# A transformer layer on one core: set-up work moved to ScalarE and its queue, and another order of the last steps

### What is the reference?

```python
def attention(x):
    Q, K, V = proj(Wq, bq), proj(Wk, bk), proj(Wv, bv)      # 16 heads of 8
    Q, K = rotate(Q), rotate(K)                             # cos * even - sin * odd, odd set to 0
    scores = where(causal, Q @ K.T / sqrt(8), -1e10)
    return softmax(scores) @ V @ Wo.T + bo

x = layernorm(x + attention(x))
y_fb = gelu(x @ fw1 + fb1) @ fw2 + fb2                      # dense block
y = 0
for e in range(8):
    keep, overflow = the first CAP eligible tokens of expert e, the others
    y[overflow] = y_fb[overflow]
    y[keep] += (gelu(x[keep] @ W1[e] + b1[e]) @ W2[e] + b2[e]) * score[keep, e]
out = layernorm(x + y)
```

### What does the change do?

In the opening, the four loads of weights and biases come ahead of the angle tables, and `ident_bf` is loaded with them. The eight copies that reorder the biases move from VectorE to ScalarE. The constant rows of `KM[0]` are no longer made by two GpSimd instructions on 32 x 4096 elements: VectorE adds two slices of the identity to a small tile `picks`, and ScalarE copies it out to the 32 x 4096 elements and issues the three transfers that carry the rows to the other key tiles. The other constants are issued after the biases. Of the first sequence's eight reads of the stacked parts, four are issued by ScalarE after its `middle_part`. The constants for the second part of the kernel and the clearing of `y_dram` are issued by ScalarE at the end of steps 1 to 6 and no longer by SyncE. In the tail, the residuals of the dense batches 14 and 15 come ahead of the last two batches of kept rows, on VectorE, GpSimd and ScalarE.

```diff
@@ -401,9 +403,8 @@
 
 
         heads_loaded = [probs[:, i, 0:P] for i in range(2)]
-        FIRST = 16 * 5
-        const_loads = [(wv, "wv"), (ident_bf, "ident_bf"),
-                       (mask_neg, "mask_neg"), (wo, "wo"), (wr, "wr")]
+        FIRST = 16 * 6
+        const_loads = [(wv, "wv"), (mask_neg, "mask_neg"), (wo, "wo"), (wr, "wr")]
         CONSTS = 16 * (len(const_loads) + QB + 1)
 
         def v1_slots(tile):
@@ -462,56 +463,29 @@
                 sp.dma_start(x_in[f.mod][:, :, :],
                              x_dram[bass.ds(f.n, 1)].rearrange("o p s d -> p (o s) d")).then_inc(x_in_dma[f.par], 16)
 
-            def moe_load(dst, name):
-                flat = dst[tuple(slice(None) for _ in dst.shape)]
-                if name == "token_no":
-                    flat = val_parts[:, 0:3, :].rearrange("p v k -> p (v k)")
-                elif len(dst.shape) == 3:
-                    flat = flat.rearrange("p a b -> p (a b)")
-                sp.dma_start(flat, consts[name]).then_inc(moe_in, 16)
-
-            def clear_rows(n):
-                rows = slice(n * CLEAR_ROWS * P, (n + 1) * CLEAR_ROWS * P)
-                sp.dma_start(y_dram[rows, :].rearrange("(p c) d -> p (c d)", p=P), zeros[:, :]).then_inc(y_zero, 16)
-
-            def later_loads(n):
-
-                if n == 1:
-                    sp.dma_start(fb2[:, :], ins["L0_ffn_fb2"].partition_broadcast(P)).then_inc(moe_in, 16)
-                    sp.dma_start(b2[:, :, :], ins["L0_ffn_b2"].partition_broadcast(P)).then_inc(moe_in, 16)
-                elif n < 6:
-                    for dst, name in moe_loads[n - 2::4]:
-                        moe_load(dst, name)
-                    clear_rows(n - 2)
-
             load_x(seq(0))
+            for half, name in enumerate(("even", "odd")):
+                sp.dma_start(heads_loaded[half], consts[f"wqk_{name}"]).then_inc(first_in, 16)
+                sp.dma_start(bias_rows[:, half, :], consts[f"b_{name}"].rearrange("p o -> o p")).then_inc(first_in, 16)
+            load([(ident, "ident"), (ident_bf, "ident_bf")], first_in)
             for half, name in enumerate(("cos", "sin")):
                 angles = consts[name][0:2 * GROUPS * ROT].rearrange("x (o t) -> x o t", o=1)
                 sp.dma_start(table_dram[half].rearrange("(x j) t -> x j t", j=JT),
                              angles.to_broadcast([2 * GROUPS * ROT, JT, T])).then_inc(tables_out, 16)
-            load([(ident, "ident")], first_in)
-            for half, name in enumerate(("even", "odd")):
-                sp.dma_start(heads_loaded[half], consts[f"wqk_{name}"]).then_inc(first_in, 16)
-                sp.dma_start(bias_rows[:, half, :], consts[f"b_{name}"].rearrange("p o -> o p")).then_inc(first_in, 16)
             sp.wait_ge(tables_out, 32)
             for half, table in enumerate((cos, sin)):
                 sp.dma_start(table[:, :], table_dram[half]).then_inc(tables_in, 16)
-            load(const_loads, const_in)
             sp.wait_ge(bias_set, 8)
             for half, bias in enumerate((b_even, b_odd)):
                 sp.dma_start(bias[:, :], bias_rows[:, 2 + half, :].rearrange("o (p u) -> o p u", u=1)).then_inc(bias_in, 16)
+            sp.wait_ge(cleared, 3)
+            for i in range(2):
+                sp.dma_start(stack_dram[i, len(Q_PARTS):, 0, 0:JT * ROT, :],
+                             zeros_bf[0:SHIFT_ROWS * JT, 0:T]).then_inc(spare_rows, 16)
+            load(const_loads, const_in)
             for s in range(QB):
                 sp.dma_start(bv[:, s, :], consts["bv"].partition_broadcast(P)).then_inc(const_in, 16)
             sp.dma_start(bo[:, :], ins["L0_attn_bo"].partition_broadcast(P)).then_inc(const_in, 16)
-            sp.wait_ge(cleared, 7)
-            for i in range(2):
-                sp.dma_start(stack_dram[i, len(Q_PARTS):, 0, 0:JT * ROT, :],
-                             zeros_bf[0:SHIFT_ROWS * JT, 0:T]).then_inc(spare_rows, 16)
-            sp.wait_ge(km_cleared, RING)
-            sp.wait_ge(km_picks, 2)
-            for i in range(1, RING):
-                sp.dma_start(KM[i][USED_ROWS:SLOT, :, :, :].rearrange("p g j t -> p (g j t)"),
-                             KM[0][USED_ROWS:SLOT, :, :, :].rearrange("p g j t -> p (g j t)")).then_inc(km_rows_in, 16)
 
             def write_parts(f, ready, side, pairs, part, count):
 
@@ -530,6 +504,9 @@
                 if g_first == 0:
                     sp.wait_ge(stack_out[f.par], f.half * 16 * PART_WRITES + 16 * PART_WRITES)
                     if f.least == 0:
+                        sp.wait_ge(cleared, 7)
+                        sp.wait_ge(km_cleared, RING)
+                        sp.wait_ge(km_picks, 1)
                         sp.wait_ge(spare_rows, 32)
                     if f.least >= RING:
                         sp.wait_ge(s_ps, f.n * TILES - 3 * TILES)
@@ -570,10 +547,6 @@
                 sp.wait_ge(x1_sb, z.n * QB + QB)
                 sp.dma_start(x1_seq[bass.ds(z.n, 1)].rearrange("o p s d -> p (o s) d"),
                              x1[z.par][:, :, :]).then_inc(x1_dma[z.par], 16)
-
-            def constants(f):
-                if 1 <= f.least < 6:
-                    later_loads(f.least)
 
             def step(q):
                 each(q, 0, load_next)
@@ -586,8 +559,9 @@
                 each(q, 2, store_shift)
                 each(q, 0, read_stacks, 0, 1)
                 each(q, 2, read_shift)
-                each(q, 0, read_stacks, 1, GROUPS)
-                each(q, 0, constants)
+                each(q, 0, read_stacks, 1, 2)
+                if q[0] is None or q[0].least > 0:
+                    each(q, 0, read_stacks, 2, GROUPS)
 
             pipeline(sp, step)
 
@@ -1062,6 +1036,40 @@
 
         @block.scalar
         def _(act):
+            def moe_load(dst, name):
+                flat = dst[tuple(slice(None) for _ in dst.shape)]
+                if name == "token_no":
+                    flat = val_parts[:, 0:3, :].rearrange("p v k -> p (v k)")
+                elif len(dst.shape) == 3:
+                    flat = flat.rearrange("p a b -> p (a b)")
+                act.dma_start(flat, consts[name]).then_inc(moe_in, 16)
+
+            def clear_rows(n):
+                rows = slice(n * CLEAR_ROWS * P, (n + 1) * CLEAR_ROWS * P)
+                act.dma_start(y_dram[rows, :].rearrange("(p c) d -> p (c d)", p=P), zeros[:, :]).then_inc(y_zero, 16)
+
+            def first_stacks():
+
+                act.wait_ge(stack_out[0], 16 * PART_WRITES)
+                for g in range(2, GROUPS):
+                    for side in range(2):
+                        to = (QS[0], KM[0][:, g, :, :])[side][g * SLOT:g * SLOT + USED_ROWS, :, :]
+                        heads = stack_dram[0, 0:USED_ROWS // ROT, side, g * JT * ROT:(g + 1) * JT * ROT, :]
+                        act.dma_start(to.rearrange("p j t -> p (j t)"), heads.rearrange("r (i j) t -> r i (j t)", j=JT)
+                                      ).then_inc(stack_in[0], 16)
+
+            def constants(f):
+
+                if f.least == 1:
+                    act.dma_start(fb2[:, :], ins["L0_ffn_fb2"].partition_broadcast(P)).then_inc(moe_in, 16)
+                    act.dma_start(b2[:, :, :], ins["L0_ffn_b2"].partition_broadcast(P)).then_inc(moe_in, 16)
+                if 1 <= f.least < 4:
+                    for dst, name in moe_loads[f.least - 1::3]:
+                        moe_load(dst, name)
+                if 3 <= f.least < 7:
+                    act.wait_ge(cleared, 3)
+                    clear_rows(f.least - 3)
+
             def exps(b, *tiles):
                 for i in tiles:
                     if b.least >= 1 and i % 3 == 0:
@@ -1143,6 +1151,8 @@
                 if q[3] is None and q[4] is not None:
                     gelu(0, 1)
                 each(q, 0, middle_part)
+                if q[0] is not None and q[0].least == 0:
+                    first_stacks()
                 each(q, 3, exps, 3)
                 each(q, 5, layer_norm, 1)
                 each(q, 3, exps, 4, 5)
@@ -1155,6 +1165,24 @@
                 if q[3] is None and q[4] is not None:
                     gelu(0, 2, 3)
                 each(q, 3, exps, 9, 10)
+                each(q, 0, constants)
+
+            act.wait_ge(first_in, FIRST)
+            for half in range(2):
+                by_row = bias_rows[:, 2 + half, :].rearrange("p (s g i u v) -> p s u g i v", s=2, g=GROUPS, u=2, v=2)
+                by_head = bias_rows[:, half, :].rearrange("p (s u g v i) -> p s u g i v", s=2, u=2, g=GROUPS, v=2)
+                for side in range(2):
+                    for upper in range(2):
+                        act.copy(by_row[:, side, upper], by_head[:, side, upper]).then_inc(bias_set, 1)
+            act.wait_ge(picks_sb, 1)
+            act.wait_ge(km_cleared, 1)
+            act.copy(KM[0][0:SLOT, :, :, :].rearrange("p g j t -> p g (j t)"),
```

(34 more changed lines are left out.)

### Where does the old version spend its time?

One profiled execution on the slowest core, in us unless ns is written; L12 is line 12 of the kernel. 1 busy time (PEld: TensorE's weight loads), 2 busy tenths in 40 slices (PEclk: granted clock), 3 DMA queues, 4 the chain that ended last, 5 costly groups with the idle time before them and its releaser, 6 DMA issues. The chain is left out here.

```text
span 705.1 us, 20953 instructions
## 1 busy us (share of the span) xinstructions
PE 611.0 (87%) x6874; PEld 399.0 (57%) x6874; DVE 496.4 (70%) x1337; ACT 404.7 (57%) x847; POOL 388.6 (55%) x691
## 2 busy tenths in 40 slices
PE   1168798999999999999999999997899999999920
PEld 0024465665666666666666666554566666776710
DVE  8265776888878888888888888764699995331550
ACT  0104576777777777776776777776544543633540
POOL 8003454566566566666656656656214557777554
PEclk9996999999999999999999999999999999999975
DMA  2343333333333323333333333200311213552411
GB/s 65 72 122 94 102 99 100 92 75 77 96 78 80 96 73 77 95 75 78 92 79 77 91 81 77 69 12 9 104 47 47 73 52 97 153 162 62 140 57 36
DMA packets 95639, 57.52 MB, mean 82 GB/s; under 512 B 20439, under 2 KB 86312, under 8 KB 95569
## 3 DMA queue, kind: packets, MB, share of 16 engines
q1 hardware_dynamic: 93672, 53.14, 29.0%
q0 software_dynamic: 1920, 3.79, 1.9%
HBM read 32.04 MB, written 25.07 MB: 81 GB/s over the span
## 5 line engine op out<-in xcount | busy, mean ns | idle before, releaser
L1860 POOL TENSOR_SCALAR_AFFINE_SELECT probs<-probs 128x256 f32<-128x256 f32 (+1 forms) x384 | 190.3, 501 | 182.1 <-ACT probs L1070 170.9
L1070 ACT ACTIVATE probs<-bank 128x512 f32<-128x512 f32 x384 | 215.5, 597 | 60.0 <-PE bank L760 59.7
L1336 DVE TENSOR_REDUCE row_max<-bank 128x2 f32<-128x512 f32 (+8 forms) x384 | 192.7, 550 | 41.8 <-PE bank L737 39.9
L760 PE MATMUL bank<-q_ring,KM 128*128 128x256 bf16 (+1 forms) x1024 | 144.0, 250 | 13.2 <-DMA q_ring<-shift_out 8.7
L760 PEld LDWEIGHTS bank<-q_ring,KM 128*128 128x128 bf16 x1024 | 70.2, 98 | 75.1 <-issue 35.3
L724 PE MATMUL bank<-KM,q_ring 128*32 128x512 bf16 (+6 forms) x1536 | 96.0, 338 | 11.9 <-DMA KM<-stacked_parts 6.9
L775 PE MATMUL bank<-probs,V 128*32 128x256 f32 x1024 | 81.6, 392 | 2.1 <-POOL probs L1860 2.1
L1083 ACT ACTIVATE KM<-bank,fb 128x512 f32<-128x512 f32 x64 | 43.6, 686 | 58.2 <-PE bank L829 56.9
L829 PE MATMUL bank<-x1T_all,fw 128*128 128x512 f32 x128 | 64.1, 619 | 0.1
L898 PEld LDWEIGHTS bank<-fw,KM 128*128 128x128 f32 x512 | 60.0, 192 | 5.4 <-issue 5.3
L898 PE MATMUL bank<-fw,KM 128*128 128x128 f32 x512 | 61.6, 276 | 0.0
(11 more groups left out here) (190 smaller groups left out, 1013.9 us busy)
## 6 DMA issues: line engine op xcount, KB each, us to landing
stacked_parts<-parts SPq DMA_DIRECT2D x128, 64.0 KB, 2.1
KM<-stacked_parts SPq DMA_DIRECT2D x128, 48.0 KB
q_ring<-stacked_parts SPq DMA_DIRECT2D x96, 48.0 KB
x_in<-in_L_attn_x SPq DMA_DIRECT2D x32, 128.0 KB, 2.2
stacked_parts<-parts SPq DMA_DIRECT2D x32, 128.0 KB, 2.0
x_rows<-x SPq DMA_DIRECT2D x32, 128.0 KB, 1.9
x_in<-x_rows SPq DMA_DIRECT2D x16, 256.0 KB, 2.9
w<-in_L_ffn_W SPq DMA_DIRECT2D x16, 256.0 KB, 3.4
```

Of the source, the lines that this page charges most:

```text
L760: mm = pe.matmul(score_ps[i % 2][:, h * width:(h + 1) * width], KM[b.mod][:, first + h, j, kb * P:(kb + 1) * P], QS[b.mod][:, j, kb * P:T] ...
L1070: act.activation(probs[:, i, :], score_ps[i % 2][:, :], ACT.Exp, scale=SCALE).then_inc(p_sb, 1)
L1336: reduced = dve.tensor_reduce(row_max[:, s, g0:g0 + count], max_ring[u % 2][:, at:at + count * keys].rearrange("p (g k) -> p g k", k=keys) ...
L1860: pool.affine_select(out=diag, in_=diag, pattern=[[0, heads], [1, P]], compare_op=ALU.is_ge, fill=0.0, base=0, channel_multiplier=-1).then ...
```

### How long did it take before?

| what | value |
|---|---|
| median of 3 runs | 704.17 us |
| the profiled execution | 706.84 us, its span 705.1 us |
| TensorE matmul busy | 611.0 us, 87% of the span |
| VectorE busy | 496.4 us, 70% |
| ScalarE busy | 404.7 us, 57% |
| GpSimd busy | 388.6 us, 55% |
| mean granted clock of TensorE | 0.967 |

### Faster or slower?

Change in run time: -1.7%.

The changed kernel takes 692.44 us (median of 4 runs, 691.06 to 694.04), the kernel before beside it 703.66 us. The ratio is 0.9829, with a 95% interval of 0.9807 to 0.9852: 12.0 us of 703.7 (10.4 to 13.6); the medians of these runs lie 11.2 us apart. The profiled executions took 694.04 us (span 692.3) and 706.84 us (span 705.1).

The account below looks back on a forecast made before the run. The prediction took the end to be set by the opening, where TensorE waits for the first stacked parts, and the tail, where the scatter waits for the last dense store: 6.4 + 3.8, about 10 us, giving 694 us, between 689 and 699.

Parts of the forecast that it names:

- 6.4 us of the opening: Opening: of the first maxima running some 9.5 us earlier, the pipeline keeps 6 to 7 us; 6.4 enters the sum.
- 3.8 us of the tail: Tail: the last residual can follow TensorE at 673.5, so the scatter of kept rows starts 3.8 us earlier.
- it would no longer be issuing constants when the rotation ends: Opening, SyncE: free when the rotation ends, so the writes start near 18 us and not 23.71.
- the first copy of xT near 14 us: Opening, ScalarE: this copy, at 7.23 us before, waits behind bias copies and a wide copy of at most 6 us.
- the rotation near 16.5: Opening: the rotation comes near 16.5 us in place of 18.84.
- the writes near 18: Opening, SyncE: the writes start near 18 us and not 23.71.
- the first product near 27.5: Opening, TensorE: the first maxima run near 27.5 us, some 9.5 us earlier than 37.17.
- the eight reads, split over two queues: Opening: reads of the first sequence's stacked parts should take half of the 6 us or so they took.
- What the pipeline keeps of the opening: Second sequence: gains less, as SyncE issues its eight reads alone and ScalarE delays the second xT; 6 to 7 us kept.
- the constants on ScalarE may cost 1 us in the filling steps and give SyncE as much: Filling steps: issuing the constants costs ScalarE perhaps 1 us and gives SyncE as much.
- the last kept rows are ready before their turn: Tail: the last kept rows are ready in time, beside a scatter that starts 3.8 us earlier.
- The strongest way to the other side: Rival: ScalarE's copies and issues eat the opening's gain, delay steps 1 to 6 by 2 us each; near 708; slower 0.02.

### Why was the prediction right, and where its steps missed?

The prediction was 694 us, 10 us less than before, from 6.4 us of the opening and 3.8 us of the tail; measured were 692.44 us and 11.2 us by the medians, 12.0 by the ratio. That the total came so near is in part luck: the opening gave more than forecast, the tail less, and the constants moved to ScalarE, which were put at nothing, gave some more.

The main cause is the rebuilt opening. Alone, with the later constants and the tail as before, it took 7.7 us off (ratio 0.9890, interval 0.9870 to 0.9911), and it starts the first product on stacked parts at 28.48 us in place of 37.17. Before, the biases sat behind eight copies that should take 0.76 us in all. They took 7.66, since two of these copies of 0.16 us took 3.63 and 3.60 us, each while one of GpSimd's two selects of 3.62 us ran; with the same copies on VectorE and no selects, the longest took 0.165 us. So what freed them was that the selects were gone, more than the move to ScalarE. The Trainium skill, SBUF — State Buffer, section "Who interferes with whom", says that a VectorE instruction in a mode that uses the port pair shared with GpSimd contends with GpSimd: the one that issues first holds the pair for its whole instruction, and the other is blocked. The trace agrees: the first select starts 0.03 us ahead of the copy that it holds, and the longest copy and the length of a select differ by 0.01 us. That these copies ran in such a mode is inferred from that match. The rest of the opening's gain is SyncE: the prediction said that it would no longer be issuing constants when the rotation ends, and the writes do start 1.8 us after the rotation and no longer 4.9. (What SyncE issued from 18.91 to 23.66 us before were spare rows of zeros, the key tiles' constant rows and the second sequence's input.) The shares of these causes are read from the rows; no run put back the selects or the old order of the loads one at a time.

Forecast were the first copy of xT near 14 us, the rotation near 16.5, the writes near 18 and the first product near 27.5; measured were 12.77, 15.36, 17.16 and 28.48. One step there missed: the eight reads, split over two queues, were to take half of their time. The issuing did halve, to 3.2 us, but the stretch from the first read to the first product fell only from 7.94 to 6.58 us. The data of both queues lands 3.35 us after the last issue, where one queue's landed 2.0 us after it. The Trainium skill, DMA: Bandwidth & Descriptors, section "Issuing engines are not separate DMA queues", says that transfers of all engines end on the same 16 DMA engines and that a second issuer saves issue time only. These numbers agree, as no more than the issue time was saved. The prediction's own terms did not make 27.5 either: before, the first product started 13.46 us after the writes, and 3 us less than that behind writes near 18 gives 28.5.

What the pipeline keeps of the opening was put at 6 to 7 us, and 7.7 (6.3 to 9.1) were measured: the size holds, but the reason given for the loss explains little of it. It was to be SyncE's eight reads of the second sequence and ScalarE's late copy of xT. With the opening alone the gain falls only from 8.7 us at the first product to 7.7 at step 2 and 6.7 at step 3 (step k is the one in which sequence k is transposed, projected and rotated). In the whole change it falls to 3.2 at step 3, because the constants that ScalarE issues at the end of step 1, 512 KB of `b2` among them, go out beside the second sequence's writes: SyncE then waits 4.2 us for these and not 1.5. With those transfers moved to steps 5 and 6 the wait was 1.5 us and the gain at step 3 was 6.6 us. The end moved by 1.2 us (691.39 us; ratio 0.9812), with an uncertainty of 2.4, so the times do not settle how much of this loss is won back later. The traces speak for most of it: with the old tail, an execution that was only 3.5 us ahead at step 3 was 12.8 us ahead at step 12.

The step that failed is the term "the constants on ScalarE may cost 1 us in the filling steps and give SyncE as much", a net of nothing. Moved alone in the kernel before they took 3.9 us off (ratio 0.9944, interval 0.9923 to 0.9964). Behind the new opening they are worth less, or are measured less well: with the constants alone back on SyncE the kernel took 695.98 us (0.9871 against 0.9829), 3.0 us more, but with the old tail the same exchange made only 0.6 us (0.9890 against 0.9882), each with an uncertainty of some 2.3. What they give is shorter waits. SyncE issues almost without a gap from step 4 to step 6 of the kernel before; the shift of the scores is read late, TensorE waits for it in every step from 4 to 7, up to 2.4 us, and in step 7 it then runs at a lower granted clock, 0.77 (the third figure from the end) in the 5 us from 120:

```profile
73.47 0.61 PE L760 MATMUL bank<-q_ring,KM 128*128 128x256 bf16 x4 [1.78 <-DMA q_ring<-shift_out]
...
88.04 0.61 PE L760 MATMUL bank<-q_ring,KM 128*128 128x256 bf16 x4 [1.28 <-DMA q_ring<-shift_out]
...
101.92 0.61 PE L760 MATMUL bank<-q_ring,KM 128*128 128x256 bf16 x4 [0.60 <-DMA q_ring<-shift_out]
...
117.57 0.61 PE L760 MATMUL bank<-q_ring,KM 128*128 128x256 bf16 x4 [2.37 <-DMA q_ring<-shift_out]
```

```profile
120.00:125.00 5.00, 5.00 (x63) 3.06 (x56) 3.21 (x9) 2.96 (x6) 2.37 (x5) 0.77 0.40 96
```

These waits make 6.0 us, and 5.6 and 4.6 in the other two kernels with the constants on SyncE; with the constants on ScalarE they make 0 to 1.6 us in five kernels, 1.6 in the whole change. They stand in the trace of before, but the prediction took no gain from them. The opening's gain and this one probably overlap: alone they make 7.7 and 3.9 us, with the tail's 3.0 that is 14.6, and together 12.0, but the difference of 2.6 us is no larger than its uncertainty.

In the tail 3.8 us were forecast and 3.0 measured: with the old order put back, the first scatter starts 12.4 us after the last dense product's end, with the new one 9.4. The last residual does follow TensorE at once, as forecast. What failed is "the last kept rows are ready before their turn". GpSimd must finish its part of the last kept rows before it may scatter anything, and after the reordering this ends at 672.58 us, 0.63 us before the first scatter, while the last store had landed near 671.8 (issued at 669.5, 2.3 us to landing). So the scatter waits for GpSimd's kept rows and no longer for the store: it comes 3.35 us after the last store's issue in place of 2.64, and these 0.7 us are nearly all that is missing of the 3.8.

The strongest way to the other side, ScalarE overrun by its new work at 2 us in each of steps 1 to 6, did not come: ScalarE's copies took 1.10 and 3.60 us, below the bounds used, steps 1 to 6 took 87.4 us together after 84.7 before (83.5 in the kernel with the old tail, the same work up to there), and the steps from the eighth to the last take 13.0 to 13.8 us in both kernels. Its price of 708 us was not the sum of its terms, either: 694, the 6.4 us eaten and six times 2 us make 712.

### What carries over to other kernels?

A short instruction that takes many times its usual length is best read beside what another engine runs in the same microseconds: here two wide selects on GpSimd made 0.16 us copies last 3.6 us, and the copies stood on the path to the first product. A queue that issues without a gap through the filling steps is a bottleneck that the engines' busy shares do not show; the sign is a compute engine that waits for a small transfer in every step, and moving rarely needed loads to another queue shortened these waits from 6.0 to 1.6 us. Loads that are not urgent should still not go out beside the writes that the next step reads back, and work put behind a reordered step should be traced on every engine that has to finish it in program order: here GpSimd's last kept rows became the last wait, and took 0.7 us of the tail's gain.

### What did the runs show of the hardware?

ScalarE copied 32 x 4096 BF16 elements in 3.60 us, and GpSimd's select on a tile of that size took 3.62. A 1 x 32 copy took 0.22 us on ScalarE and 0.16 on VectorE. A GpSimd memset seems to hold VectorE's copies too, as far as rows can tell: of the eight weight copies of the changed kernel, the five that start during a memset of 1.80 us (from 6.30 us) took 1.5 to 1.8 us, and the three that start after it 0.16 to 0.17.

ScalarE's table load takes 1.28 us, and where it falls depends on what precedes the first activation. In the changed kernel it ran at 0.81 us, in idle time; with the bias copies back on VectorE it ran at 6.53, behind a wait, and the rotation moved from 15.36 to 16.71 us.

A wait on TensorE can cost more than its length, through the clock. In the changed kernel with the later constants back on SyncE, a wait of 1.92 us until 110.69 us was followed by a lower clock: 0.66 in the mean of the 5 us from 110, in which eight products took 1.08 and not 0.64 us, so that for a part of the stretch the lower of the two levels was granted, 1.2 and not 2.4 GHz; with the whole change the same came after a wait of 1.64 us at 68.97, with 0.71 in the 5 us from 70. Not every such wait did it: in the kernel before, one of 1.78 us at 73.47 was followed by a clock of 1.00, and in the kernel with the constants on SyncE so was one of the same 1.92 us at 67.10. The whole change and the whole change with the old tail, the same work up to the tail, differ by 3.8 us at step 8 and also in this: the one without the wait of 1.64 us kept a clock of 1.00 there.
